# Expert routing in seven pieces, the causal mask by VectorE, five score banks, new seam factors, and a new order behind the last substitution step

### Which function is being tuned?

```python
# layer 0: routing (2 of 4 groups, then 4 of 32 experts), causal attention with 16 heads
scores = jax.nn.sigmoid(logits); sfc = scores + router_bias[None, :]
group_scores = lax.top_k(grp, 2)[0].sum(-1); _, gidx = lax.top_k(group_scores, TOPK_GROUP)
_, topk_idx = lax.top_k(tmp, TOP_K)
topk_w = topk_w / (topk_w.sum(-1, keepdims=True) + 1e-20) * SCALE
scores = jnp.where(causal[None, None], scores, -jnp.inf)
attn = jax.nn.softmax(scores, axis=-1); out = attn @ v
# the seam: layer norm of x, then zrms of the normed x
xn = _layernorm(x, axis=-1)
v = jnp.mean(x * x, axis=-1, keepdims=True); x * jax.lax.rsqrt(v + EPS) * (1.0 + w)
# layer 1: delta rule, sequential over tokens in the reference, chunks of 128 in the kernel
q = q * jax.lax.rsqrt(jnp.sum(q * q, -1, keepdims=True) + EPS)
k = k * jax.lax.rsqrt(jnp.sum(k * k, -1, keepdims=True) + EPS)
q = q * DK ** (-0.5)
core = gated_delta_rule(q, k, v, g, beta)
core = core * jax.lax.rsqrt(jnp.mean(core * core, -1, keepdims=True) + EPS) * gate_norm_w
core = core * jax.nn.silu(z)
```

### What does the change do?

Four parts.

1. Routing of layer 0. The three pieces of VectorE work between expert pairs 2 to 4 become seven pieces, one behind each of the pairs 2 to 8. Nine expert pairs instead of seven come before the first maxima, `hdt` has twelve slots instead of eight (four in space that is free by then), and the down projections begin one step later.
2. Attention. The 64 mask matmuls go. VectorE takes the minimum of each pair of exponentials' diagonal blocks and a tile of 0 above the diagonal and 3e38 elsewhere, on the probabilities in SBUF, and `pv` waits for that. Five banks hold scores for the first three groups instead of four. The softmax denominators of the first three groups are gathered into a 128x128 tile, inverted there, and spread by four matmuls; before, VectorE inverted a 96x512 tile.
3. Seam. The factor of z is the power -1/2 of var(1+e1)+e0*e1, straight from the variance. Before, it was a product of two powers and needed a reciprocal. GpSimd raises the two halves in two calls, the half for z first.
4. Behind the last `sub` step. The squares of the queries are made by GpSimd instead of ScalarE; norms of the queries come later, in the first chunk; the gates, the first inversion and the turned values are interleaved anew over other banks; the key part of `stat2` becomes `statk` and runs early.

```diff
-SBANK = (1, 3, 0, 2)
+SBANK = [((1, 3, 0, 2, 4)[n % 5] if n < 36 else (3, 0, 2, 1)[n % 4]) for n in range(48)]
-PA = 7
-HSLOTS = 8
+PA = 9
+HSLOTS = 12
 def schedule_l0():
-    order += [("gu", 2), ("froute", 0), ("hdt", 2), ("gu", 3), ("froute", 1), ("hdt", 3), ("gu", 4), ("froute", 2), ("fw",), ("hdt", 4)]
-    order += [("gu", 5), ("hdt", 5), ("gu", 6), ("hdt", 6)]
+    for p in range(2, 8):
+        order += [("gu", p), ("froute", p - 2), ("hdt", p)]
+    order += [("gu", 8), ("froute", 6), ("fw",), ("hdt", 8)]
...
-        if 2 <= v < 17:
+        if 3 <= v < 18:
             order.append(("wbd", down))
...
-        fill = {1: [("pv", g - 1, 2)] if g else [("maxT", 1), ("maxrows", 1)], 2: [("nd",)] if g == NQ - 1 else [],
-                3: [("pv", g, 0)], 4: [("pv", g, 1)], 5: [("pv", g, 3)]}
+        fill = {0: [("pv", g - 1, 3)] if g else [], 1: [("pv", g - 1, 2)] if g else [("maxT", 1), ("maxrows", 1)],
+                3: [("nd",)] if g == NQ - 1 else [], 4: [("pv", g, 0)], 5: ([("rep",)] if g == NQ - 1 else []) + [("pv", g, 1)]}
 def schedule_l1():
-    order += [("sub", 4), ("silu", 4), ("cz", 1), ("xs",), ("ssq", 4), ("facc", 3), ("facc", 4), ("silu", 6), ("prepq", 0), ("ssq", 6), ("sz", 1)]
-    order += [("vs", m) for m in range(8, 12)] + [("ssr", 1), ("prepq", 1), ("sst", 1), ("qk", 0), ("stat", 1), ("rr", 1), ("prepq", 2), ("cz", 2)]
-    order += [("vs", 12), ("vs", 13), ("stat2",)]
-    order += [("tr", 0)] + inv(0, 0) + [("qk", 1), ("vs", 14), ("vs", 15), ("prepq", 3)] + inv(0, 1) + [("cv", 0), ("qk", 2), ("sz", 2), ("cz", 3)]
+    order += [("sub", 4), ("xs",), ("facc", 3), ("facc", 4), ("cz", 1), ("sil", 4), ("sil", 6), ("cz", 2), ("sz", 1), ("prepq", 0), ("tr", 0), ("sqr", 4)]
+    order += [("sz", 2), ("cz", 3), ("vs", 8), ("vs", 9), ("vs", 10), ("inv", 0, 0), ("qk", 0), ("prepq", 1), ("sz", 3), ("vs", 11), ("inv", 0, 1)]
+    order += [("vs", m) for m in range(12, 16)] + [("qk", 1), ("ssq", 4), ("sqr", 6), ("inv", 0, 2), ("cv", 0), ("inv", 0, 3), ("ssq", 6)]
+    order += [("kt", 0), ("tr", 1), ("sdl", 0), ("ssr", 1), ("sst", 1), ("stat", 1), ("rr", 1), ("prepq", 2), ("inv", 1, 0), ("qk", 2), ("ss", 0)]
+    order += [("prepq", 3), ("so2", 0), ("nrm0", 0), ("inv", 1, 1), ("qk", 3), ("stat2",), ("nrm1", 0), ("cv", 1)]
...
             def score(g, j):
-                for hh in range(2):
-                    for kt, col in parts:
-                        last = mm(bk[hh][:, col:col + P], W["identb"][:], W["maskt"][:], start=False, stop=True,
-                                  skip_group_check=True)
             def pv(g, kt):
-                need("a_p", 12 * g + {0: 4, 1: 8, 3: 8, 2: 12}[kt])
+                need("v_pm", 6 * g + {0: 2, 1: 4, 3: 4, 2: 6}[kt])
+            def keep(g, j):
+                if j % 2:
+                    if g == 0 and j == 1:
+                        dve.wait_ge(*s["w_half"].at(16))
+                    part, mask = diagonals(g, j)
+                    dve.wait_ge(*s["a_p"].at(12 * g + j + 1))
+                    v.tensor_tensor(part, part, mask, ALU.min).then_inc(*s["v_pm"].up)
             def gn():
-                link(v.tensor_scalar(pw[:, 0:NT], mv[:, :, 1], EPS0, None, ALU.add))
-                link(v.reciprocal(var4[:, :], pw[:, 0:NT]))
-                link(v.tensor_tensor(var4[:, :], var4[:, :], mv[:, :, 1], ALU.mult))
-                v.tensor_scalar(pw[:, NT:2 * NT], var4[:, :], EPS1, None, ALU.add).then_inc(*s["v_var1"].up)
+                v.tensor_scalar(pw[:, NT:2 * NT], mv[:, :, 1], 1.0 + EPS1, EPS0 * EPS1, ALU.mult, ALU.add).then_inc(*s["v_var1"].up)
+                v.tensor_scalar(pw[:, 0:NT], mv[:, :, 1], EPS0, None, ALU.add).then_inc(*s["v_var1"].up)
                 v.memset(gT, NEG)
             def gz():
-                link(v.tensor_tensor(rz, rs[:, 0:NT], rs[:, NT:2 * NT], ALU.mult))
```

More of the change, by code:

```diff
@@ L212, in schedule_l1 @@
+    assert made == [FIRST_PART, FIRST_PART], made
+    for c in range(1, NT):
+        last = c - 1
+        order += [("sw", c), ("nrm2", last, 0)] + inv(c, 2) + [("so1", c)] + inv(c, 3) + [("kt", c)]
+        order += [("nrm2", last, 1)] + ([("tr", c + 1)] if c < NT - 1 else []) + [("sdl", c)]
+        order += inv(c + 1, 0) + [("ss", c), ("ct", last)]
         order += ([] if c < NT - 1 else ffn(1)) + [("so2", c), ("nrm0", c)] + inv(c + 1, 1) + ([] if c < NT - 1 else ffn(1)) + [("nrm1", c)]
@@ L307, in build, with diagonals @@
         OS = cut([NQ, S])
+        here = at[0]
         qs3 = cut([3, S], BF16); ks3 = cut([3, S], BF16)
+        QK6 = arena[0:P, here:at[0]]
         wt = cut([S], parts=E0)
         rden, att, rden3, att3 = qf, qf2, kf[:, 0:P], kf2[:, 0:P]
+        def diagonals(g, j):
+            i = SPOS[j // 2]
+            slot = 10 * (g % 2) + 5 * (i // 6) + i % 6
+            mask = W["keep"][:].unsqueeze(1)
+            if i % 6 == 0:
+                return PT[:, slot:slot + 2, 0:P], mask.broadcast_to((P, 2, P))
+            if i % 6 == 2:
+                part = PT[:, slot:slot + 2, :].rearrange("p a (b n) -> p a b n", b=NT)[:, :, 0:NT:NT - 1, :]
+                return part, mask.unsqueeze(1).broadcast_to((P, 2, 2, P))
+            return PT[:, slot, :].rearrange("p (b n) -> p b n", b=NT)[:, 0:NT:2, :], mask.broadcast_to((P, 2, P))
         PT = cut([20, S])
@@ L315, in build @@
         at[0] = l0_end - 10 * S
-        SG = cut([2, S]); HDT = cut([HSLOTS, S])
+        SG = cut([2, S]); HDT = cut([8, S])
+        spare = [xn.rearrange("p a b -> p (a b)")] + [QK6[:, S * k:S * k + S] for k in range(3)]
+        hdt_at = lambda p: HDT[:, p % HSLOTS, :] if p % HSLOTS < 8 else spare[p % HSLOTS - 8]
         assert at[0] <= l0_end
@@ L616, in score @@
                     need("d_m2" if n else "d_m", 32)
-                if n == 0:
-                    need("w_half", 16)
                 pair = 2 * g + i // 6
-                free = (("a_sg", NPAIR), ("v_t", NPAIR), ("v_max", NU - 3), ("v_max", NU))
-                bk = [after(*(free[m] if m < 4 else ("a_p", m - 3)), SBANK[m % 4]) for m in (n, n + 1)]
+                free = (("a_sg", NPAIR), ("v_t", NPAIR), ("v_max", NU - 3), ("v_max", NU), ("v_max", NU - 2))
+                bk = [after(*(free[m] if m < 5 else ("a_p", earlier(SBANK, m) + 1)), SBANK[m]) for m in (n, n + 1)]
                 parts = {0: [(0, 0)], 2: [(1, 0), (3, 384)], 4: [(2, 0)]}[i % 6]
@@ L651, in nd, with rep @@
                 need("v_os", NQ - 1)
-                need("v_max", NU)
-                for i in (1, 0):
+                need("v_t", NPAIR)
+                for t in range(NT):
                     for g in range(NQ - 1):
-                        rows = slice(32 * g, 32 * g + 32)
-                        last = mm(bank[4 if i else 5][rows, :], W["pick"][:, i, :], OS[:, g, :],
-                                  start=True, stop=True, tile_position=(0, 32 * g), skip_group_check=True)
+                        last = mm(bank[5][32 * t:32 * t + 32, 0:P], W["dens"][:, g, :], OS[:, g, t * P:(t + 1) * P],
+                                  start=(g == 0), stop=(g == NQ - 2), tile_position=(0, 32 * t), skip_group_check=True)
+                last.then_inc(*s["p_nd"].up)
+                need("a_p", 12 * (NQ - 1) - 1)
+                for g in range(NQ - 1):
+                    last = mm(bank[4][32 * g:32 * g + 32, :], W["pick"][:, 0, :], OS[:, g, :],
+                              start=True, stop=True, tile_position=(0, 32 * g), skip_group_check=True)
+                last.then_inc(*s["p_nd"].up)
+            def rep():
+                need("v_rd", 1)
+                for t in range(NT):
+                    last = mm(bank[5][0:96, t * P:(t + 1) * P], W["rep"][:, t, :], rden[:, 0:P], start=True, stop=True)
                 last.then_inc(*s["p_nd"].up)
@@ L761, in ssq @@
                 def ssq(m0):
-                    bk = after("a_vw", HV, 4) if m0 >= HK else after("a_xn1T", 1, 1)
+                    bk = after("a_sz", 7, 6) if m0 >= HK else after("a_xn1T", 1, 1)
                     for m in (m0, m0 + 1):
-                        pe.wait_ge(*s["a_sq"].at(m + 1))
+                        pe.wait_ge(*(s["g_sq"].at(m - HK + 1) if m >= HK else s["a_sq"].at(m + 1)))
                         j = m % HK
@@ L793, in prepq @@
                     need("a_qkv", 2 * HK)
-                    bk = after(*(("v_xs", 1), ("v_fo", 20), ("v_qk", 1), ("v_qk", 2))[i], (1, 0)[i % 2])
+                    bk = after(*(("v_xs", 1), ("v_fo", 20), ("v_sse", 2), ("v_kd", 2))[i], KQBANK[i])
                     for h in range(HK):
@@ L812, in cv @@
                     for i in range(2):
-                        bk = after(*(("v_o", 2 * c - 1 + i) if c else (("v_sse", 2), ("v_xs", 1))[i]), 4 + i)
+                        bk = after(*(("v_o", 2 * c - 1 + i) if c else ("a_sz", 5 + i)), 4 + i)
                         for h in range(4):
@@ L882, in kt @@
                     if c < NT - 1:
-                        bk = after(*(("a_sz", 8), ("v_kd", 2), ("a_ct", 2))[c], 7)
```

(53 more changed lines are left out.)

121 lines of the change are left out of this document (71 added, 50 removed).

### Where does the old version spend its time?

One profiled execution on the slowest core, in us unless ns is written; L12 is line 12 of the kernel. 1 busy time (PEld: TensorE's weight loads), 2 busy tenths in 40 slices (PEclk: granted clock), 3 DMA queues, 4 the chain that ended last, 5 costly groups with the idle time before them and its releaser, 6 DMA issues.

```text
span 348.7 us, 5302 instructions; the slowest of 8 cores (342.1 to 348.7 us)
## 1 busy us (share of the span) xinstructions
PE 307.7 (88%) x1941; PEld 195.5 (56%) x1941; DVE 231.9 (67%) x682; ACT 153.0 (44%) x282; POOL 84.8 (24%) x72
## 2 busy tenths in 40 slices
PE   7792999897999899959978899589989989999995
PEld 3340455564333344526645554448979788877763
DVE  4578399989321759799699953453777757454753
ACT  1140221012687229688557788233343524633540
POOL 4230145451000014200387742200303103211000
PEclk9998799999899999987999999755999989999999
DMA  7968577950120000622411052000000000011001
GB/s 162 313 243 196 139 145 197 292 172 2 28 100 2 2 0 3 150 94 62 118 63 59 2 141 42 0 2 0 2 1 2 3 0 2 2 60 61 2 0 30
DMA packets 19622, 25.21 MB, mean 72 GB/s; under 512 B 10004, under 2 KB 14060, under 8 KB 19340
## 3 DMA queue, kind: packets, MB, share of 16 engines
q1 hardware_dynamic: 17020, 14.18, 16.8%
q10 hardware_dynamic: 2576, 10.70, 9.5%
HBM read 21.86 MB, written 3.01 MB: 71 GB/s over the span
## 4 chain that ended last, share of the span: by engine, by line
PE 59%; DVE 18%; issue 10%; ACT 6%; POOL 4%; DMA 3%; POOLq 0%; DVEq 0%; ACTq 0%; SPq 0%
PE bank L958 5%; PE bank L580 4%; PE bank L507 4%; PE bank L946 3%; PE bank L567 3%; PE bank L572 3%; PE bank L643 3%; ACT arena L1144 3%; PE bank L906 2%; PE bank L503 2%; ACT arena L1078 2%; PE bank L741 2%; DMA arena<-scrg 2%; PE bank L915 2%; DVE arena L1741 2%
## 5 line engine op out<-in xcount | busy, mean ns | idle before, releaser
L958 PEld LDWEIGHTS bank<-wring,arena 128*128 128x128 f32 x256 | 34.5, 200 | 21.9 <-issue 13.9
L958 PE MATMUL bank<-wring,arena 128*128 128x128 f32 x256 | 36.2, 288 | 4.6 <-DVE arena L1890 2.0
L946 PE MATMUL bank<-arena,wring 128*128 128x512 f32 x64 | 34.7, 625 | 3.4 <-DVE arena L1741 2.9
L1315 POOL TENSOR_TENSOR arena<-arena 128x511 f32<-128x511 f32 (+2 forms) x24 | 27.5, 1146 | 30.4 <-DVE arena L1669 22.4
L1064 ACT ACTIVATE arena<-bank 128x512 f32<-128x512 f32 x17 | 10.2, 598 | 49.7 <-PE bank L567 44.9
L1231 ACT ACTIVATE arena<-bank,w_small 128x512 f32<-128x512 f32 x32 | 21.6, 694 | 22.0 <-PE bank L946 22.0
L1289 POOL TENSOR_TENSOR arena<-arena 128x512 f32<-128x512 f32 x16 | 20.3, 1271 | 38.5 <-DMA arena<-scrw 23.0
L1078 ACT ACTIVATE arena<-bank 128x512 f32<-128x512 f32 (+1 forms) x48 | 21.5, 542 | 13.5 <-PE bank L631 13.4
L1536 DVE TENSOR_REDUCE arena<-bank 128x4 f32<-128x512 f32 x40 | 25.5, 678 | 0.0
L1337 POOL TENSOR_TENSOR junk<-arena 128x512 f32<-128x512 f32 x8 | 8.1, 1039 | 67.2 <-DVE arena L1846 38.9
L1144 ACT ACTIVATE arena<-bank,w_small 128x512 f32<-128x512 f32 x32 | 19.4, 690 | 7.0 <-PE bank L741 7.0
(11 more groups left out here) (304 smaller groups left out, 602.9 us busy)
## 6 DMA issues: line engine op xcount, KB each, us to landing
arena<-scrw SPq DMA_DIRECT2D x32, 128.0 KB, 3.9
wring<-in_w_last ACTq DMA_DIRECT2D x6, 512.0 KB, 3.4
arena<-scrg SPq DMA_DIRECT2D x4, 512.0 KB, 8.0
w_Wqkvz<-in_Wqkvz ACTq DMA_DIRECT2D x1, 1536.0 KB
arena<-in_gu ACTq DMA_DIRECT2D x1, 1152.0 KB, 11.5
wring<-in_w_last SPq DMA_DIRECT2D x2, 512.0 KB, 5.5
arena<-scrq SPq DMA_DIRECT2D x4, 192.0 KB, 4.5
arena<-scrk SPq DMA_DIRECT2D x4, 192.0 KB, 6.1
```

The source lines that it names most:

```text
L946: mm(bank[HBANK[f]][:, :], wring[:, e % 2, k * P:(k + 1) * P], xn1T, start=True, stop=True).then_inc(*s["p_fh"].up)
L958: last = mm(bank[o][:, t * P:(t + 1) * P], GH[:, f % 2, t * P:(t + 1) * P], wring[:, e % 2, FC * P + k * D:FC * P + (k + 1) * D], start=(f ...
L1315: tt(v[:, k:S], v[:, k:S], TAP[3 * (m % 2) + k - 1][:, 0:S - k], ALU.add).then_inc(*s["g_tap"].up)
```

### How fast was the old version?

| what | us |
|---|---|
| time, median of three runs | 361.32 (350.35 to 363.65) |
| the profiled execution: its time | 350.53 |
| its slowest core, core 1: span | 348.7 |
| PE busy | 307.7 (88%) |
| DVE busy | 231.9 (67%) |
| ACT busy | 153.0 (44%) |
| POOL busy | 84.8 (24%) |
| stretch 20 to 40 us: PE busy, granted clock | 13.66, 0.83 |
| stretch 220 to 240 us: PE busy, granted clock | 15.63, 0.57 |

### What was expected?

TensorE was taken to bound most of the kernel, 307.7 us busy of 348.7. Gains of 4, 3, 1 and 8 us made 16 off 350.35, giving 334; with some reappearing as waits, 338 us, range 330 to 349.

### Faster or slower?

The kernel now needs 2.9% less time.

The changed kernel takes 0.9712 of the time of the kernel before, with a 95% interval of 0.9657 to 0.9767: about 10.1 us off 350 us. Its five executions have a median of 350.56 us (339.69 to 364.73), those of before 361.32 us (350.09 to 377.95). The high values in both lists are executions in which some cores ran at a lower TensorE clock; the ratio leaves them out. The profiled execution took 339.69 us, that of before 350.53.

What follows compares the result with a forecast made beforehand.

Steps and rivals of the forecast that it cites:

- the new order behind the last substitution step: Starting the inversion without the query norms removes some 5 us of waiting; a higher clock adds 3 counted: 8 us.
- The prediction's warning: Some of the summed gain reappears as waits around 60 to 88 us and in the first chunk, hence 338 us, not 334.
- the term of the attention: Exponentials of layer 0: without mask matmuls ScalarE becomes the bound, 21.5 us for all 48; four groups win 3 us.
- the base of the sum: The 350.35 us of the fastest run before the change, from which the gains of all four parts were subtracted.
- The routing: Between 25 and 35 us, seven pieces fill most of TensorE's 6.3 idle us with gate and up work; 4 us counted.
- The seam: Three small dependent VectorE steps, one product and part of the 1.65 us power call leave the path: 1 us.
- the discount: Whole kernel: the forecast was raised from 334 to 338 us because some gain would reappear as waits.

### Why was the prediction partly right and partly wrong?

The times in this section are, where nothing else is said, means of the spans of the undisturbed cores, those with a mean granted clock of 0.92 or more. By that measure the kernel before takes 345.8 us and the whole change 334.2 us, 11.6 us less.

The main cause of the measured outcome is the new order behind the last substitution step: alone it takes 8.0 us off (337.8 us). The prediction had 8 us for it, some 5 us from removed waits and 3 from a higher clock. Both mechanisms are there. The query norms, with a power call of 2.92 us on GpSimd, no longer stand ahead of the inversion. From the first expert matmul of layer 1 to the end, with this part alone, TensorE is idle 4.2 to 7.0 us less than on the same core before, on all six undisturbed cores of the profile. The low clock behind the wait, on core 2 0.50 from 225 to 240 us before, shrinks to a mean of 0.66 in one stretch of 5 us in the changed kernel. With this part alone the same 1226 matmuls are busy 5.0 to 5.7 us less on four of the six cores; on the other two they are busy 0.3 us less and 3.4 us more, so this share differs from core to core. Filling the waits in the old order with four matmuls whose result nobody reads took 4.8 us off by itself (341.0 us); so the clock alone can account for more than half.

The prediction's warning that part would reappear in the first chunk also held: in the medians over the cores 15.1 us are gained up to the first product with the inverse, and 6.6 us are given back behind it, where the norms now come due.

Two steps failed, the term of the attention and the base of the sum.

The attention was put at 3 us, because without the mask matmuls ScalarE would take over as the bound at 21.5 us for 48 exponentials. By those figures a group of twelve, 6.5 us before, would gain 1.1 us; 0.7 us was counted. A group takes 6.01 us at full clock instead of 6.46, so it gains 0.45 us, and four groups take 24.0 us, not 21.5. ScalarE is busy 5.34 us of the 6.02 us of one of them. The rest is a path that the prediction left out: the new minimum on VectorE (0.70 us), then the products with V that wait for it (0.85 us), then the next score matmuls (0.37 us). Twenty-four products with V instead of eight come at the end, behind the eight matmuls that spread the denominators, and the stretch from the last exponential to the variances grew from 6.9 to 8.0 us. So the whole stretch from the first score matmul to the variances went from 34.7 to 35.2 us. It follows the clock at its start: with a mean clock of 1.00, 0.86, 0.72 and 0.64 from 84 to 96 us it takes 34.4, 34.8 to 35.5, 35.6 to 35.7, and 37.1 us; before all eight cores took 34.5 to 34.7. Alone, this part made the kernel 2.7 us slower (348.5 us), of which its own stretch is about 0.5 us. Most of the rest lies in unchanged code of layer 1, at lower clocks; why the clock is lower there isn't shown.

The base was the fastest run of before, 350.35 us, though the median of before, 361.32 us, was known. 338 us was thus a forecast for an execution like the fastest: 12.4 us off, where the ratio says 10.1, and the two best executions after took 339.69 and 340.56 us. The median of all five is 350.56 us, above the upper bound of 349 us. The median of before less the forecast gain is itself 349 us, so the range had no room above it.

The routing, 4 us, was sized right for the place and wrong for the end. Its stage is 4.7 us shorter in the median, but alone it was worth 1.1 us in the spans (344.7 us). The gain depends on a fall of the clock ahead of the changed code. Cores at 1.00 between 20 and 25 us both before and after have the first score matmul 4.9 to 6.7 us sooner; cores at 0.50 in both, 0.2 and 0.8 us, and the slowest core of the changed kernel is one of them (89.2 us against 89.4). The kernel before has three cores with that fall too, but there TensorE waits for the routing anyway. With the routing alone four of six undisturbed cores had the fall early and gained 1.2 us at most. Of the two others one kept its gain and ended after 338.6 us; the other was 4.9 us ahead at the start of layer 1, and the unchanged instructions up to the inversion then took 74.8 us instead of 71.7. Moving the later weight loads away from this stage left the mean as it was (333.7 against 334.2 us). On the slowest core of the changed kernel, though, GpSimd waits 7.6 us for the broadcasts of the routing weights, and the stretch to the first score matmul is 39.6 us instead of 36.6; on a core that began as late, with the loads moved, it was 36.6 us.

The seam, 1 us, came out at 0.9 us (24.4 against 25.3).

In sum, the three parts other than the last were put at 8 us before the discount and measured 3.6 us together, in an experiment with eight undisturbed cores, and 3.6 us again as the difference of the whole change and its last part. Routing alone makes 1.1 us and attention alone costs 2.7 us, which with the seam would be a loss. Why they do better together is open; three of eight cores have the early fall in the profile of the whole change and four of six in that of the routing alone, and the spreads between cores, 7 to 14 us from the shortest to the longest, are larger than the terms. That 12.4 us for the whole lies near the measured 10.1 to 11.6 is in part luck: the discount of some 4 us, meant for waits that would reappear, covers the missing terms of the attention and the routing.

### What carries over to other kernels?

Where a window with a low clock stands right behind an empty one, count both: moving a side computation out from in front of the wait was worth 8.0 us here, and only filling the wait with spare matmuls 4.8 us. A gain in an early stage needn't be a gain at the end, even where all that follows is unchanged work; give it a discount of its own and look at several cores. Once the waits of a stage are filled, a low clock that they used to hide costs its full price. Before a mask moves from TensorE to another engine, follow the path from one group to the next through the new operation, not only the engine that is relieved.

### What was not expected of the hardware?

The same instructions, begun 4.9 us sooner with the routing alone, took 3.1 us longer on core 3 (74.8 us against 71.7), with 0.83 in two windows where the clock had been 1.00.

In the same execution of the changed kernel, same program, cores 0, 2 and 6 had a granted clock of 0.50 between 20 and 25 us and the other five 1.00, and the cores' spans range from 329.9 to 337.9 us. In the kernel before cores 2, 5 and 6 had it. What tips a core one way or the other isn't shown by these traces.
